# Attention with keys moved inside SBUF, values one key tile per step, and fill work at the head of each group

## The edit

`scr_k` goes: SyncE copies the key parts from `k_hi` and `k_lo` straight into their rows of `k_st`, 12 DMAs of 64 KB for each of groups 1 to 3. The value products are issued for one key tile per step, those of step s - 1 in step s; where the turned maxima are placed, the last group's next scores are issued a step ahead and two value products behind. The maxima go at two per step throughout, with four instead of two ahead of the steps. The upper half's maxima are placed by VectorE. Fill matmuls, whose results are thrown away, stand before group 1's first maxima, before the first turn, in steps 0 and 1, at each group's head and before the tail; some are of the kind and rows of the maxima's own matmuls. The last group's sums and scales come two steps earlier, GpSimd's work on them is reordered, and the tail issues one scores step ahead of the projection.

```diff
@@ -40,7 +40,7 @@
 WARM_LOAD = 4
-BUSY_STEP, BUSY_LAST_GROUP = 2, 8
+BUSY_STEP, BUSY_TURN, BUSY_LEAD, BUSY_GROUP, BUSY_LAST_START, BUSY_LAST_GROUP, BUSY_CLOSE = 3, 5, 3, 6, 2, 5, 5
 WARM_NORM = 6
...
@@ -123,7 +123,6 @@
         scr_q = nc.dram_tensor("scr_q", (D, COPIES, OWN), f32, kind="Internal").ap()
-        scr_k = nc.dram_tensor("scr_k", (D, COPIES, SEQ), f32, kind="Internal").ap()
...
@@ -150,32 +149,27 @@
-        FAST_STEPS, FAST_RATE = 2, 3
+        FILLED_STEPS = 2
         TURN_LAG = 2
-        LEAD = 2
-        SUM_STEP = 3
+        LEAD, LEAD_TURN = 4, 2
+        SUM_STEP = 2
         SCALE_LAG = 3
-        LAST_SUM_STEP = 2
-        COPY_STEP = 1
-        values_at = {s: [s - 3, s - 2] for s in range(3, FULL + 2, 2)}
-        values_at[FULL + 2] = [FULL, FULL + 1]
-        values_at.update({s: [s - 1] for s in range(FULL + 3, STEPS + 1)})
+        LAST_SUM_STEP = 0
         LAST_SCALE_LAG = 2
...
         later = [i for g in range(1, NG) for i in max_items(g)]
-        first_items = max_items(0) + [("turn", 0)] + later[:LEAD]
+        first_items = max_items(0) + later[:LEAD_TURN] + [("turn", 0)] + later[LEAD_TURN:LEAD]
         step_items, taken, turn_at = {s: [] for s in range(STEPS)}, LEAD, {}
...
-            n = FAST_RATE if s < FAST_STEPS else 2
-            for item in later[taken:taken + n]:
+            for item in later[taken:taken + 2]:
                 step_items[s].append(item)
...
                     turn_at[min(s + TURN_LAG, NT * item[1] - 1)] = item[1]
-            taken += n
+            taken += 2
             if NT < s < FULL and s % NT == SUM_STEP:
...
@@ -184,7 +178,7 @@
         mixed = {("V", 0): (2, 0), ("stack_k", 0, 1): (0, 1), ("K", 1, 0): (2, 1), ("K", 0, 1): (2, 0), ("K", 1, 1): (2, 2),
-                 ("V", 1): (2, 2), ("V", 2): (0, 1), ("V", 3): (2, 0)}
+                 ("V", 1): (2, 2), ("V", 2): (0, 3), ("V", 3): (2, 0)}
...
@@ -192,6 +186,7 @@
+        TURNS = sorted(turn_at)
         ring = first_items + [i for s in range(STEPS) for i in step_items[s]]
...
@@ -227,12 +222,12 @@
         q_saved = sem("q_saved")
-        k_saved = [sem(f"k_saved{j}") for j in range(KT)]
         q_loaded, ones_loaded = sem("q_loaded"), sem("ones_loaded")
...
         max_joined, max_rounded, max_split = sem("max_joined"), sem("max_rounded"), sem("max_split")
+        upper_placed = sem("upper_placed")
         scores_filled, probs_ready, pv_done = sem("scores_filled"), sem("probs_ready"), sem("pv_done")
...
@@ -244,6 +239,7 @@
+        K_MOVES = GP * 2 * COPIES
         k_order = [step for step in prep if step[0] == "K"]
...
@@ -357,34 +353,17 @@
-            def save(dst, hi, lo, saved, copies):
-                n = hi.shape[-1]
-                high = slice(0, 2) if copies[0] == 0 else slice(1, 3)
-                low = slice(2, 3) if copies[0] == 0 else slice(0, 1)
-                sp.dma_start(dst[:, high, :], hi.bitcast(f32).unsqueeze(1).to_broadcast([P, 2, n])).then_inc(saved, 16)
-                return dst[:, low, :], lo.bitcast(f32).unsqueeze(1)
-
...
                 sp.wait_ge(q_hi_ready, 1)
-                lows = [save(scr_q[t * P:(t + 1) * P], q_hi[:, t, :], q_lo[:, t, :], q_saved, Q_COPIES)
-                        for t in range(KT)]
+                for t in range(KT):
+                    hi = q_hi[:, t, :].bitcast(f32).unsqueeze(1).to_broadcast([P, 2, OWN])
+                    sp.dma_start(scr_q[t * P:(t + 1) * P, 0:2, :], hi).then_inc(q_saved, 16)
                 wait_evacuated(sp, "Q")
-                for dst, src in lows:
-                    sp.dma_start(dst, src).then_inc(q_saved, 16)
-
-            def save_k(c, j):
-                cols = slice(c * CW, (c + 1) * CW)
-                sp.wait_ge(k_hi_ready, k_order.index(("K", c, j)) + 1)
-                dst, src = save(scr_k[j * P:(j + 1) * P, :, cols], k_hi[:, j, cols], k_lo[:, j, cols], k_saved[j],
-                                K_COPIES)
-                if j == 0:
-                    wait_evacuated(sp, "K", c, j)
-                else:
-                    sp.wait_ge(k_cut, c + 1)
-                sp.dma_start(dst, src).then_inc(k_saved[j], 16)
+                for t in range(KT):
+                    sp.dma_start(scr_q[t * P:(t + 1) * P, 2:3, :], q_lo[:, t, :].bitcast(f32).unsqueeze(1)
+                                 ).then_inc(q_saved, 16)
             q_rows = scr_q.rearrange("(p e d) i t -> e (d i) p t", e=2, d=DH)
-            k_rows = scr_k.rearrange("(p e d) i t -> e (d i) p t", e=2, d=DH)
...
@@ -392,24 +371,33 @@
-            def load_k(g):
-                pairs = slice(GP * g, GP * (g + 1))
-                for e in range(2):
-                    sp.dma_start(k_st[own_rows(e), pairs, :].bitcast(f32), k_rows[e][:, pairs, :]
-                                 ).then_inc(k_loaded[g], 16)
+            def move_k(g, part):
+
+                src = (k_hi, k_lo)[part]
+                for p in range(GP * g, GP * (g + 1)):
+                    j, first = 2 * DH * p // P, 2 * DH * p % P
+                    for e in range(2):
+                        for i in range(COPIES):
+                            if K_COPIES[i] == part:
+                                rows = slice(HALF * e + MAX_ROWS + i, HALF * e + TILE_ROWS, COPIES)
+                                sp.dma_start(k_st[rows, p, :].bitcast(f32),
+                                             src[first + DH * e:first + DH * (e + 1), j, :].bitcast(f32)
+                                             ).then_inc(k_loaded[g], 16)
...
             save_q()
-            save_k(0, 0)
             load_q()
-            save_k(1, 0)
-            sp.wait_ge(k_saved[0], 16 * 2 * NCH)
-            load_k(1)
-            save_k(0, 1)
-            save_k(1, 1)
-            sp.wait_ge(k_saved[1], 16 * 2 * NCH)
-            for g in range(2, NG):
-                load_k(g)
+            sp.wait_ge(k_hi_ready, k_order.index(("K", 1, 0)) + 1)
+            move_k(1, 0)
+            wait_evacuated(sp, "K", 0, 0)
+            wait_evacuated(sp, "K", 1, 0)
+            move_k(1, 1)
+            sp.wait_ge(k_hi_ready, 2 * NCH)
+            move_k(2, 0)
+            sp.wait_ge(k_cut, NCH)
+            move_k(2, 1)
+            for part in range(2):
+                move_k(3, part)
             wait_preparation(sp)
...
@@ -533,12 +521,12 @@
             spread_recips(1)
+            high_rows(1)
             split_maxima(3)
             scale_outputs(1)
-            high_rows(1)
+            low_rows(1)
             spread_recips(2)
             scale_outputs(2)
-            low_rows(1)
             for t in range(OT):
...
@@ -615,10 +603,9 @@
                 wait_ring_filled(act, ("turn", g))
-                for e in range(2):
-                    src = ring_bank(("turn", g))[max_rows(e), :].rearrange("r (p t) -> r p t", p=GP)
-                    last = nc.scalar.activation(q_st[max_rows(e), GP * g:GP * (g + 1), :], src, ACT.Copy)
-                last.then_inc(ring_free(("turn", g)), 1)
+                src = ring_bank(("turn", g))[max_rows(0), :].rearrange("r (p t) -> r p t", p=GP)
+                nc.scalar.activation(q_st[max_rows(0), GP * g:GP * (g + 1), :], src, ACT.Copy
+                                     ).then_inc(ring_free(("turn", g)), 1)
...
@@ -686,9 +673,8 @@
             for s in range(STEPS):
-                for item in step_items[s]:
-                    if item[0] == "turn":
-                        place_maxima(item[1])
+                if s and s % NT == 0 and s <= FULL:
+                    copy_outputs(s // NT - 1)
                 for unit in units(s):
...
@@ -699,12 +685,12 @@
                     keep_values(PARTS - 1)
-                if s > NT and s % NT == COPY_STEP and s <= FULL + COPY_STEP:
-                    copy_outputs(s // NT - 1)
-                elif s == CLOSING + 1:
+                if s == CLOSING + 2:
                     square_own(0)
                 for item in step_items[s]:
-                    if item[0] == "scale":
+                    if item[0] == "turn":
+                        place_maxima(item[1])
+                    elif item[0] == "scale":
                         keep_recips(item[1])
...
@@ -838,6 +824,12 @@
+            def place_upper(g):
+
+                wait_ring_filled(dve, ("turn", g))
+                src = ring_bank(("turn", g))[max_rows(1), :].rearrange("r (p t) -> r p t", p=GP)
+                nc.vector.tensor_copy(q_st[max_rows(1), GP * g:GP * (g + 1), :], src).then_inc(upper_placed, 1)
+
...
@@ -860,6 +852,8 @@
                             join_maxima(item[1])
+                    elif item[0] == "turn":
+                        place_upper(item[1])
                     elif item[0] == "sum":
...
@@ -969,6 +963,13 @@
+
+            def busy_rows(first, e, count):
+
+                for n in range(count):
+                    rows = half_rows((e + n) % 2)
+                    nc.tensor.matmul(score_bank(first + (e + n) % 2), q_st[rows, 0, 0:P], k_st[rows, 0, 0:CW],
```

(44 more changed lines are left out.)

## The program it belongs to

```python
x = x + rotate(x * spectral_gate, q_right)
n = g1 * x * rsqrt(mean(x * x) + 1e-6) + b1        # g1, b1 from cond
q, k, v = n @ Wq.T, n @ Wk.T, n @ Wv.T             # 16 heads of 16
p = softmax(q @ k.T / sqrt(16))
x1 = x + (p @ v) @ Wo.T
n = g2 * x1 * rsqrt(mean(x1 * x1) + 1e-6) + b2
out = x + x1 + (silu(n @ gate_w.T) * (n @ hid_w.T)) @ out_w.T
```

## Baseline

| what | value |
|---|---|
| three runs | 136.84, 138.29, 140.61 us; median 138.29 |
| profiled execution | 138.35 us, span 136.6 us on its slowest core, core 3 |
| spans of the 8 cores | 127.9 to 136.6 us |
| busy on core 3 | TensorE 124.0 us, VectorE 73.9, ScalarE 71.4, GpSimd 45.1 |
| 64 maxima of 128x512 on VectorE | 685 ns mean |
| 64 exponentials of 128x512 on ScalarE | 605 ns mean |
| key loads from DRAM to `k_st` | 6 issues of 384 KB, 7.1 us from issue to landing |
| the last four of them, on SyncE of core 0 | 2.12 us of issuing |

### Its profile

The page is one execution under the profiler, slowest core; times in us unless marked ns, Lnnn a source line. Parts: engine busy times, 40 slices in busy tenths (PEclk is TensorE's granted clock), DMA queues, the critical chain, the costliest instruction groups (busy, mean ns, idle before and its releaser), DMA issues.

```text
span 136.6 us, 2674 instructions; the slowest of 8 cores (127.9 to 136.6 us)
## 1 busy us (share of the span) xinstructions
PE 124.0 (91%) x994; PEld 90.4 (66%) x994; DVE 73.9 (54%) x164; ACT 71.4 (52%) x166; POOL 45.1 (33%) x55
## 2 busy tenths in 40 slices
PE   5999898999989999999899998998949999979992
PEld 5988785755567554365454545576736889969990
DVE  0547996866773774734868786400032027454551
ACT  3005389534433643556757895787735723534440
POOL 6216434751429200000021895296086200020000
PEclk9999999999999995555999999999995599999999
DMA  2987105876299499997000000000000000000101
GB/s 71 245 281 270 44 6 194 276 149 252 25 205 363 122 198 161 287 389 336 0 0 0 5 0 0 0 5 0 7 2 0 0 0 0 5 0 0 41 4 38
DMA packets 5861, 13.59 MB, mean 100 GB/s; under 512 B 808, under 2 KB 2560, under 8 KB 5720
## 3 DMA queue, kind: packets, MB, share of 16 engines
q1 hardware_dynamic: 5272, 12.47, 32.0%
q10 hardware_dynamic: 576, 0.95, 2.0%
HBM read 9.10 MB, written 4.19 MB: 97 GB/s over the span
## 4 chain that ended last, share of the span: by engine, by line
PE 68%; DVE 15%; ACT 5%; issue 4%; DMA 3%; POOL 3%; ACTq 0%; DVEq 0%; POOLq 0%
PE psum L960 14%; PE psum L1068 10%; PE psum L1226 10%; PE psum L1122 9%; PE psum L1107 9%; DVE half_max L838 5%; PE psum L1140 4%; DMA qc<-in_coef 3%; PE psum L971 3%; PE psum L1073 2%; DVE xs L786 2%; ACT prob L696 1%; PE psum L990 1%; PE psum L1081 1%; PE psum L1169 1%
## 5 line engine op out<-in xcount | busy, mean ns | idle before, releaser
L838 DVE TENSOR_REDUCE half_max<-psum 128x1 f32<-128x512 f32 x64 | 40.8, 685 | 18.3 <-PE psum L1068 18.1
L696 ACT ACTIVATE prob<-psum 128x512 f32<-128x512 f32 x64 | 33.9, 605 | 17.9 <-PE psum L1107 17.7
L1068 PE MATMUL psum<-k_st,q_st 50*128 50x512 f32 x64 | 21.4, 488 | 1.9 <-DVE half_max L838 1.7
L1107 PEld LDWEIGHTS psum<-q_st,k_st 50*128 50x128 f32 x160 | 14.3, 219 | 9.1 <-issue 5.0
L1107 PE MATMUL psum<-q_st,k_st 50*128 50x256 f32 (+1 forms) x160 | 19.1, 338 | 0.1
L1226 PE MATMUL psum<-yn,f_rows 128*128 128x128 f32 x128 | 17.0, 276 | 0.0
L1226 PEld LDWEIGHTS psum<-yn,f_rows 128*128 128x128 f32 x128 | 15.7, 191 | 0.3 <-issue 0.2
L1122 PE MATMUL psum<-prob,v_sb 128*32 128x256 f32 x192 | 15.4, 447 | 0.0
L1068 PEld LDWEIGHTS psum<-k_st,q_st 50*128 50x128 f32 x64 | 9.2, 206 | 8.5 <-DVE half_max L838 4.5
L445 POOL TENSOR_TENSOR inv_rms<-ms_eps,neg_half 128x2 f32<-128x2 f32 (+1 forms) x6 | 4.3, 722 | 18.4 <-ACT ms_eps L563 18.3
L966 PE MATMUL psum<-ident 128*128 128x128 f32 x47 | 8.4, 347 | 1.6 <-POOL ident L426 1.6
(11 more groups left out here) (130 smaller groups left out, 213.9 us busy)
## 6 DMA issues: line engine op xcount, KB each, us to landing
f_rows<-in_ft SPq DMA_DIRECT2D x1, 3072.0 KB, 16.8
k_st<-scr_k SPq DMA_DIRECT2D x6, 384.0 KB, 7.1
scr_k<-k_hi SPq DMA_DIRECT2D x4, 512.0 KB, 6.2
scr_k<-k_lo SPq DMA_DIRECT2D x4, 256.0 KB, 6.2
w_raw<-in_wt SPq DMA_DIRECT2D x3, 256.0 KB, 8.7
q_st<-scr_q SPq DMA_DIRECT2D x2, 288.0 KB, 5.8
x_t<-in_xt ACTq DMA_DIRECT2D x1, 512.0 KB, 6.4
x_t<-in_xt SPq DMA_DIRECT2D x1, 512.0 KB, 9.5
```

Source lines behind the costliest of these rows:

```text
L696: nc.scalar.activation(prob[:, unit % PROBS, :], score_bank(unit), ACT.Exp, scale=DH ** -0.5).then_inc(probs_ready, 1)
L838: nc.vector.tensor_reduce(out=half_max[:, g % 2, u // 2, u % 2, half:half + 1], in_=ring_bank(item), axis=AX.X, op=ALU.max).then_inc(ring_ ...
L1068: last = nc.tensor.matmul(dst, q_st[half_rows(e), p, t * P:(t + 1) * P], k_st[half_rows(e), p, half * 512:(half + 1) * 512], start=True, s ...
L1107: last = nc.tensor.matmul(score_bank(unit)[:, n * width:(n + 1) * width], k_st[half_rows(e), p, kt * P:(kt + 1) * P], q_st[half_rows(e), p ...
```

## Expected

It took TensorE's queue order to bound attention where the clock holds, and the granted clock to cost more on other cores. Sum: 138.3 - 5.2 - 2.4 - 1.3 + 1.5 = 130.9 us, range 126.5 to 136.5.

## Timing with the edit

Run time went down by 8.4%.

The changed kernel takes 125.88 us (median of 4 runs, 125.72 to 126.41) against 139.45 us of the kernel before beside it (136.84 to 140.83). The ratio of the comparable runs is 0.9157, with a 95% interval of 0.9062 to 0.9253. The forecast was 130.9 us with a range from 126.5: the median lies 0.6 us under that range. In some runs of the kernel before and of the experiments one core or one die stood at a much lower clock than the rest; the ratios and the times called comparable leave such runs out, which is why this ratio lies above 125.88 over 139.45, 0.903.

A forecast was written before the change was run, and what follows sets the result against it.

The forecast's parts named there:

- One of the slowest core's two clock falls goes and a late one stays, minus 5.2 us: Slowest core, attention's first steps and way into projection: one of two falls goes, late one stays; minus 5.2 us.
- Minus 2.4 us at three changes of groups: At three group changes: TensorE's wait for copied maxima and first exponentials shrinks, 0.8 us saved each, 2.4 in all.
- Minus 1.3 us by the last group's sums two steps earlier: Into the projection: earlier sums remove 0.73 us for scaled outputs' low part and about as much again; minus 1.3 us.
- Plus 1.5 us for the fill on the path: In attention and before the projection: the added fill lies partly on the path, costing plus 1.5 us.
- the strongest way to the other side: Group 1's keys: 36 moves take about 19 us; 3 us late, TensorE waits, clock falls twice, time 141 us.

## Afterwards

### Why the forecast had the direction right and the size too small

What was measured: 139.45 us before, 125.88 after. The forecast was 130.9, with a range down to 126.5.

**The main cause is the fill, which keeps TensorE's granted clock at 2.4 GHz on all cores.** Taken out of the changed kernel, all else kept, the time is 142.8 us instead of 125.88: 17 us, and worse than the kernel before (138.91 beside it). Put into the kernel before, in its old order, it gives 130.84 and 131.5 us in the two runs in which no core fell, against 135.5 to 141.44 in five runs of the kernel before beside it. The granted clock of the profiled runs agrees core by core: 0.925 to 1.000 before, 0.83 to 1.00 without fill, 0.996 or more after. The Trainium skill, "TensorE: Matmul & The Clock Gate", section "HAM oscillation — how this bites in real kernels", says that a stream of matmuls broken by waits can swing between the two clocks, and names a loop that does more matmuls between the waits as a cure. The early falls here agree with that: with the early fill left out (before group 1's first maxima, before the first turn and in the first two steps), TensorE of one core stood still for 1.8 of 8 us and was then busy for 14.00 of 14 us at 0.51.

How the fill holds the clock is open. With the fill at the groups' heads, at the last group's start and before the tail left out, one core fell between 60 and 61 us, after TensorE had stood still for only 0.21 us in the 8 from 52 to 60, so covering waits is not all of it. The fill at the heads is made of 128x128 by 128x256 matmuls, while the scores around it use 50 rows; no run changed the kind of the fill.

**The second cause is the new order with the direct key moves, and it pays only under a held clock.** On cores at clock 1.00 the span goes from 127.9 us before to 122.4 to 123.9 after, and to 121.4 with the changed kernel's fill left out. The 6.5 us between 127.9 and 121.4 contain also what the kernel before spent on fill of its own, and no run parts the two. Without fill the slowest cores lose all of it and more: 142.8 us.

Point by point:

- *One of the slowest core's two clock falls goes and a late one stays, minus 5.2 us.* This step failed. Neither stayed, on any core, and the term was worth the whole gap between the slowest core and one that held its clock, 136.6 - 127.9 = 8.7 us. That is 3.5 of the 5.0 us by which the forecast was high. The three other terms of the sum came to minus 2.2 us together, and a core at full clock became 4.0 us shorter, so 1.8 us more were missed there.
- *Minus 2.4 us at three changes of groups, by the split copy of the maxima and the products held back.* Misplaced and too large. The forecast saved 0.8 us three times in a wait for the copied maxima and the exponentials, 0.49 and 1.09 us. The chain of the kernel before, on the core that held its clock, has both at one change of the three only; at the first it has neither, and at the last an exponential of 0.53 us. A group's maxima are turned (transposed by TensorE) shortly before each change. The two periods from turn to turn, with one change in each, shrank by 0.23 us together, fill included (without the fill they are 12.86 and 12.74 us, so 0.69 shorter than before's 26.29). TensorE's idle time in them was 1.80 us before and 0.88 without the fill. What took its place behind the turn, in the kernel without fill, is VectorE: the copy given to it, 0.69 us, and then its maxima, 3.69 us in one piece. The gain came before the first of these turns, 1.50 us, and after the last, 3.55.
- *Minus 1.3 us by the last group's sums two steps earlier.* The mechanism was right and the size held on cores at full clock: put back to their old step, they bring a wait of 1.4 us. But with the wait came falls of the clock at 93 us on two of the eight cores, and times of 130.12 to 132.07 us, so the step also guards the clock, which the sum had not counted. The stretch behind the last turn is 3.55 us shorter in all; no run divides the some 2 us beyond the sums between the held-back products, the reordered scores and the fill there. The 1.50 us ahead of the first of these turns are not divided either: that stretch of the chain before holds six pieces of fill, 2.6 us, and after the change two, 0.69.
- *Plus 1.5 us for the fill on the path.* Near in size, but not the same thing: leaving out all fill of attention, also that which the kernel before had, shortens a core that holds its clock by about 2 us (121.0 to 121.8 without, 122.4 to 124.6 with). The price of the added part alone was not measured in the new order.
- *The key moves might come late, in the strongest way to the other side.* They did not: 36 moves held SyncE from 30.41 to 53.28 us, 23 us and so longer than the 19 us estimated, but in the order in which the groups need them. The sum gave the moves no gain, and that was an omission: with the keys through DRAM, the same new order waits up to 3.0 us for them and takes 128.37 us, 2.5 more. That wait is one case of the feared one: the core with the 3.0 us fell from 43 to 48 us and not late, and ended at 127.9 us, far from the 141 us feared. The old order had needed these keys only after its first turn. The Trainium skill, "DMA: Bandwidth & Descriptors", section "Anatomy of one DMA — SWDGE (gpsimd) path", puts a fixed cost of about 2.0 us on one DMA of GpSimd's path. The trace has 2.3 us from issue to landing for a move of 64 KB, issued by SyncE. A load of 384 KB from DRAM took 7.1 us in the kernel before, and a save to DRAM ahead of it 6.2 us.

### What to carry to other kernels

Compare the spans and granted clocks of all cores first: a core that held its clock shows what the order of the work is worth, and the gap to the slowest shows what the clock is worth. Price a reordering and its fill together: here the order without fill was slower than the kernel before (142.8 us against 138.91), and fill alone, without any reordering, already gave 130.84 and 131.5 us. Both the early and the late part of the fill were needed: with either left out, the falls came back behind just that part, also where TensorE had hardly waited. And before a saving is counted three times, look for its wait in the chain at all three places.

### What was not expected of the hardware

- A fall lasts far longer than the waits before it: after 1.8 us idle in 8, in waits of 1.43 and 0.39 us, the clock stayed at 0.51 for 14 us in which TensorE was busy throughout.
- It is not decided by the instructions alone: with 6.20 and 6.19 of 8 us busy, one core fell and another did not, and over the runs the same core did either. The time is then that of the slowest of 8 cores.
- TensorE's idle time does not tell how often the clock falls. Between 38 and 97 us a core that held its clock was idle for 6.1 us in the kernel before, whose fill counts as work, and for 3.3 us in the new order without fill. Yet the latter had up to three falls on one core, and the kernel before at most two in its profile. Without the late fill, one core fell after 0.21 us idle in 8.
